# GpSimd's butterfly products and sums issued as four instructions each, by quarters of the columns

### What is the reference?

```python
x = x + L0_xattn(layernorm(x), ctx)      # 16 heads of 32
x = x + L0_ffn(layernorm(x), ...)        # gated MLP of width 2048, and retrieved experts
x = x + L1_xattn(layernorm(x), ctx)      # 16 heads of 64
x = x + L1_ffn(layernorm(x), ...)        # 512 -> 2048, butterfly, gelu, butterfly, -> 512

def butterfly(y, weights, dim):          # weights: (11 stages, dim/2, 2, 2)
    for stage in range(11):
        s = 2 ** stage                   # pairs (i, i + s)
        a, b = y.reshape(dim // (2*s), 2, s)[:, 0], ...[:, 1]
        na  = w00 * a + w01 * b
        nb2 = w10 * a + w11 * b
        y = stack(na, nb2)
```

### Which lines change?

Each of the four GpSimd instructions of a pass becomes four, one for each quarter of the 2048 columns (512 columns of `at_by`; 256 pairs). First come the eight products with no wait among them, then the wait for all eight, then the eight sums, then the wait for these. The elements computed, the weight DMAs, the copies and the stores are the same. The counts that the waits compare with grow accordingly.

```diff
+BUTTERFLY_PARTS = 4
...
-    v = y.rearrange("p (n two s) -> p n two s", two=2, s=st)
-    both = lambda tile, k: tile[0:rows, k:k + 2, :].rearrange("p two (n s) -> p n two s", s=st)
-    one = lambda k: t[0:rows, k, :].rearrange("p (n s) -> p n s", s=st)
-    pool.tensor_tensor(both(t, 0), v, both(w, 0), ALU.mult).then_inc(done, 1)
-    pool.tensor_tensor(both(t, 2), v, both(w, 2), ALU.mult).then_inc(done, 1)
-    hold(pool, done, base + 2, held)
-    pool.tensor_tensor(v[:, :, 0, :], one(0), one(3), ALU.add).then_inc(done, 1)
-    pool.tensor_tensor(v[:, :, 1, :], one(1), one(2), ALU.add).then_inc(done, 1)
-    hold(pool, done, base + 4, held)
+
+    QUARTER = F // BUTTERFLY_PARTS
+    v = lambda q: y[:, q * QUARTER:(q + 1) * QUARTER].rearrange("p (n two s) -> p n two s", two=2, s=st)
+    pairs = lambda q: slice(q * QUARTER // 2, (q + 1) * QUARTER // 2)
+    both = lambda tile, k, q: tile[0:rows, k:k + 2, pairs(q)].rearrange("p two (n s) -> p n two s", s=st)
+    one = lambda k, q: t[0:rows, k, pairs(q)].rearrange("p (n s) -> p n s", s=st)
+    for q in range(BUTTERFLY_PARTS):
+        pool.tensor_tensor(both(t, 0, q), v(q), both(w, 0, q), ALU.mult).then_inc(done, 1)
+        pool.tensor_tensor(both(t, 2, q), v(q), both(w, 2, q), ALU.mult).then_inc(done, 1)
+    hold(pool, done, base + 2 * BUTTERFLY_PARTS, held)
+    for q in range(BUTTERFLY_PARTS):
+        pool.tensor_tensor(v(q)[:, :, 0, :], one(0, q), one(3, q), ALU.add).then_inc(done, 1)
+        pool.tensor_tensor(v(q)[:, :, 1, :], one(1, q), one(2, q), ALU.add).then_inc(done, 1)
+    hold(pool, done, base + 4 * BUTTERFLY_PARTS, held)
...
-        butterfly_stage(pool, y[:, :], bw[n % 2], k if k < 7 else k - 7, bt, z["bf_step"], 4 * n, z["held"])
+        butterfly_stage(pool, y[:, :], bw[n % 2], k if k < 7 else k - 7, bt, z["bf_step"], 4 * BUTTERFLY_PARTS * n, z["held"])
```

### What does the profiler show before the change?

One profiled execution on the slowest core, in us unless ns is written; L12 is line 12 of the kernel. 1 busy time (PEld: TensorE's weight loads), 2 busy tenths in 40 slices (PEclk: granted clock), 3 DMA queues, 4 the chain that ended last, 5 costly groups with the idle time before them and its releaser, 6 DMA issues. The chain is left out here.

```text
span 4753.7 us, 58857 instructions
## 1 busy us (share of the span) xinstructions
PE 4316.0 (91%) x21776; PEld 3522.8 (74%) x21776; DVE 2321.1 (49%) x5667; ACT 1505.3 (32%) x3148; POOL 342.0 (7%) x140
## 2 busy tenths in 40 slices
PE   6777997879999999999999996999899965999999
PEld 4565776658888888888888885777777743888887
DVE  2556444768666666666666643333333322222222
ACT  2443553314121212121212113444444422233232
POOL 1988000000000000000000000000000000000000
PEclk8788998989999999999999998999999987999999
DMA  5443112627465656555554653000100039300100
GB/s 198 159 168 152 51 45 86 243 102 277 164 200 172 192 177 191 184 172 197 158 200 152 211 169 106 14 27 27 38 27 27 18 135 347 138 26 34 45 26 35
DMA packets 163591, 605.09 MB, mean 127 GB/s; under 512 B 25508, under 2 KB 27556, under 8 KB 130828
## 3 DMA queue, kind: packets, MB, share of 16 engines
q1 hardware_dynamic: 157292, 543.00, 33.9%
q0 software_dynamic: 3744, 50.33, 2.7%
q10 hardware_dynamic: 2304, 8.39, 0.4%
HBM read 490.24 MB, written 111.43 MB: 127 GB/s over the span
## 5 line engine op out<-in xcount | busy, mean ns | idle before, releaser
L322 PE MATMUL ff_work<-ff_xnT_s,ff_w_s 128*128 128x512 f32 x4608 | 1099.8, 392 | 1.4 <-issue 0.7
L322 PEld LDWEIGHTS ff_work<-ff_xnT_s,ff_w_s 128*128 128x128 f32 x4608 | 872.2, 190 | 183.9 <-issue 1.6
L322 PE MATMUL ff_acc<-ff_w_s,ff_hid_s 128*128 128x512 f32 x3072 | 758.1, 396 | 0.0
L322 PEld LDWEIGHTS ff_acc<-ff_w_s,ff_hid_s 128*128 128x128 f32 x3072 | 571.3, 189 | 116.5
L1494 DVE TENSOR_TENSOR ff_hid_s<-ff_hid,ff_hid_s 128x512 fp32r<-128x512 f32 x256 | 176.8, 691 | 612.4 <-ACT ff_hid_s L1406 611.4
L867 ACT ACTIVATE at_probs<-at_score,at_mx 128x154 f32<-128x154 f32 x1024 | 314.7, 393 | 476.5 <-DVE at_mx L980 476.3
L322 PE MATMUL ff_acc<-ff_wcon,ff_room 128*128 128x512 f32 x1536 | 368.6, 390 | 0.0
L322 PE MATMUL ff_work<-ff_room,ff_wexp 128*128 128x512 f32 x1536 | 366.5, 389 | 1.6 <-DVE ff_room L1852 1.6
L810 PE MATMUL at_acc<-at_v,at_ptS 128*128 128x66 f32 (+5 forms) x2560 | 341.7, 285 | 3.7 <-DVE at_xnT_s L936 2.6
L810 PEld LDWEIGHTS at_acc<-at_v,at_ptS 128*128 128x128 f32 (+1 forms) x2560 | 338.6, 208 | 6.0 <-issue 5.9
L322 PEld LDWEIGHTS ff_work<-ff_room,ff_wexp 128*128 128x128 f32 x1536 | 288.2, 188 | 61.8 <-issue 2.0
(11 more groups left out here) (185 smaller groups left out, 5216.3 us busy)
## 6 DMA issues: line engine op xcount, KB each, us to landing
ff_w_s<-scratch_w1s SPq DMA_DIRECT2D x112, 1024.0 KB, 4.8
ff_w_s<-scratch_w2s SPq DMA_DIRECT2D x224, 512.0 KB, 3.7
ff_w_s<-scratch_w1s SPq DMA_DIRECT2D x112, 512.0 KB, 4.1
at_bw<-in_up_w POOLq DMA_DIRECT2D x11, 2048.0 KB, 7.5
at_bw<-in_down_w POOLq DMA_DIRECT2D x11, 2048.0 KB, 7.5
ff_xin<-scratch_x SPq DMA_DIRECT2D x17, 1024.0 KB, 6.5
scratch_w1s<-ff_w_s SPq DMA_DIRECT2D x16, 1024.0 KB, 4.9
scratch_w2s<-ff_w_s SPq DMA_DIRECT2D x32, 512.0 KB, 5.7
```

The lines of the kernel that those rows point to most:

```text
L322: last = pe.matmul(out, lhsT(x), rhs(y), start=start and k == 0, stop=stop and k == 2)
```

### How long did it take before?

| | |
|---|---|
| median of 3 runs | 4762.35 us (4744.94 to 4763.37) |
| the profiled execution, its own time | 4755.55 us |
| its span, first to last instruction | 4753.7 us |
| granted TensorE clock, mean | 0.947 |
| PE busy | 4316.0 us (91%) |
| DVE busy | 2321.1 us (49%) |
| ACT busy | 1505.3 us (32%) |
| POOL busy | 342.0 us (7%), 140 instructions |

### Did it help?

Change in run time: -1.1%.

| | before | changed |
|---|---|---|
| median | 4761.62 us (4 runs, 4744.94 to 4763.37) | 4707.81 us (4 runs, 4702.79 to 4710.39) |
| profiled execution, own time | 4755.55 us | 4702.79 us |
| its span | 4753.7 us | 4701.0 us |

The ratio is 0.9893, with a 95% interval of 0.987 to 0.9917: 54 us faster by the medians, 53 us by the profiled executions. 4713 us had been predicted. In the changed kernel VectorE's line 924 is line 930, line 930 is 936, line 959 is 965, line 980 is 986; GpSimd's products are lines 338 and 339, its sums 342 and 343, its weight load is line 367. Other lines of attention also stand 6 further down, and the lines of the experiments another one or two.

The account below looks back on a forecast made before the run. TensorE, busy 91%, was held up by VectorE instructions that GpSimd delays. Delays of 89.6 us become 43.8, gaining 46, plus about 3 on line 930: 49 us, so 4713 us against the median; range 4682 to 4757 us.

Parts of the forecast that it names:

- What bounds the kernel, and where: Blocks beside GpSimd's work: TensorE waits on VectorE, which GpSimd delays; three full blocks are 75.3 us too long together.
- GpSimd's instructions: 88 become 352; quarter products 1.22 us, quarter sums 0.68 us; pass 15.0 to 16.7 us, last store about 504 us.
- Sums let VectorE in, products don't: VectorE gets in between sums, not across a product run of 9.8 us; three free dimensions or instruction length suspected.
- The open case that I had put down to stride 1: First pass: line 930's instruction of 106.24 us got in between products, ending at 111.58 us; stride-1 products walk two dimensions.
- Groups: VectorE's groups of four: nine meet GpSimd instead of seven, three in products at 7.0 us, six in sums at 2.5.
- The term of the sums: Six groups in GpSimd's sums wait 2.5 us each, 15 us; up to 0.7 us for each of three instructions.
- The clock: TensorE's clock: 2.6 us more per group in products; waits in the sums judged too short to cost it.
- Line 930 (now 936): VectorE's line in the first block: left out on both sides, except about 3 us gained on its first wait.
- The sum: Blocks beside GpSimd: 89.6 us before, 43.8 after, gain 46 us; with line 930's 3 us, 49 us.
- The two rules weighed: Trainium skill: the port holder blocks the other engine for one instruction; GpSimd's cores start the next without waiting for others.
- rival A: Every boundary lets VectorE in, products too: nine groups at 2.5 us, gain 70 us, 4692 us; chance 0.22.
- rival B: No boundary inside a run of quarters lets VectorE in: 112 us against 89.6, 4784 us; chance 0.10.

Follow-up runs that it names:

- the run with two free dimensions: Against the kernel before: no quarters, each three-dimensional product becomes two of 1024 elements with two free dimensions; 4763.54 us, ratio 0.9995.
- the moved load: Against the changed kernel: the next pass's weight load is issued between products and sums, no longer ahead of the products; 4704.29 us, ratio 0.9884.
- the run with the step: Against the changed kernel: a one-column memset and a wait for it between weight load and products; 4681.92 us, ratio 0.9845.
- the run with eighths: Eighths of the columns instead of quarters, in the changed kernel with a one-column memset and wait behind the load; 4667.66 us, ratio 0.9818.
- the run with 32 partitions: Against the changed kernel: a 1024-column memset on partitions 0 to 31 ahead of the sums, no wait behind it; 4772.61 us, ratio 1.0016.

### Why was the prediction right, and where it wasn't?

- *What bounds the kernel, and where.* Right: the gain sits in layer 0's attention, in the blocks beside GpSimd's work.
- *GpSimd's instructions.* Products start 1.22 us apart (465.39 to 466.61 us), sums 0.68 us, as worked out from the earlier trace rows. The last store was issued at 509.64 us, 504 had been forecast; stride-1 products start 1.38 us apart (241.03 to 242.41 us), and VectorE's instructions stand between GpSimd's.
- *Sums let VectorE in, products don't.* Right as to the fact in this kernel. The reason offered, three free dimensions or length, is refuted by the run with two free dimensions and by the moved load. What decides is what GpSimd did just ahead of the run. So the fact held by luck: the loads stand ahead of the products here, which the prediction made no use of. The open case that I had put down to stride 1 was one in which VectorE was running when the first product started; in the stride-1 pass at 244.57 us a boundary stayed closed.
- *Groups.* Nine met GpSimd, as forecast. Four instead of three touched the products, at 6.2 us on average instead of 7.0; five in the sums waited 1.5 us instead of 2.5. The term of the sums was mis-sized: single waits are 0.18 to 0.54 us, not up to 0.7.
- *The clock.* The short waits were to cost none. The one block with two short groups ran at 0.98, the others at 0.91 to 0.93, and in the run with the step, where all waits are short, blocks ran at 0.96 to 1.00: nearly right.
- *Line 930 (now 936).* This step failed: the line was left out on both sides but for 3 us of gain. Its four instructions beside GpSimd took 1.22, 5.34, 4.51 and 2.25 us before and 1.23, 1.68, 1.23 and 7.63 us after. The last arrived in the third product behind a load (145.32 us) and ate most of what the two ahead of it had given back: 1.6 us were gained.
- *The sum.* 49 us forecast, 53 us measured in the profiled executions. The number is nearer than its terms. The nine groups were to wait 36 us and waited 32.4 us, split otherwise: 24.7 us in the products against 21, and 7.7 us in the sums against 15. That three groups would meet the products was read from how the phases drift; by the products' share of a pass it would have been five, and four came, which shows neither.
- *The two rules weighed.* Neither alone decided it. VectorE is blocked for one GpSimd instruction at a time where the boundaries are open (rival A's world, 26 us more, as the run with the step shows), and for the rest of the run where they are closed (rival B's world). I had taken them as rivals; they were two halves.

### What carries over to other kernels?

Where GpSimd and VectorE both work on SBUF, read the durations of VectorE's SBUF-only instructions, not GpSimd's: 7% busy time cost 101 us. Split GpSimd's long instructions only after making sure that their boundaries are open: a tiny instruction and a wait for it, behind a DMA that GpSimd issues, opened them for 22 x 0.3 us of GpSimd's time. The same behind an instruction on a part of the partitions was not tried. And price such waits from where in the run the arrivals fall in the trace, not from an average place.

### What did the hardware show that was not expected?

- A DMA issued on GpSimd's queue ahead of a run of its instructions shuts VectorE's SBUF-only instructions out of the whole run, 9.8 us for eight products and 5.5 us for eight sums. The DMA alone does not: a VectorE instruction that began in one took 1.23 us, undisturbed, where no compute instruction followed. A 0.95 us memset on 32 of 128 partitions closed the run of eight sums up to the seventh four times and wholly once (5.4 us); the same memset on 128 partitions doesn't.
- One wait of GpSimd's queue (0.18 us of idle time) reopens the boundaries behind it; the last two of sixteen products were closed all the same, twice, in the run with eighths. VectorE running when the first instruction starts also did so (waits of 0.46 us in the changed kernel at 106.92 us, 0.52 us at 347.13 us in the run with 32 partitions), with one exception (116.67 us).
- At an open boundary a VectorE instruction of 0.68 us is in and out in 0.55 us after the boundary, and lengthens the next GpSimd instruction by 0.45 us.
